# A graph-convolution and expert layer on eight cores: the first group of nodes multiplied in plain fp32, and a new order of work per group

## What was changed

- **Group 0** isn't split. TensorE multiplies `adj_raw` and `z_raw` as they are, in plain fp32: 8 matmuls of 512 columns (`native`) in place of 24. The splits of group 0 on ScalarE, VectorE and GpSimd are gone, x2's and x's first. 17 warm-up matmuls in place of 14.
- **Chunks 2 and 3** now come in halves (`CUT` = 4); the ring of eight `adj_hi` buffers starts at chunk 2.
- **Per group:** ScalarE makes both high parts of adj ahead of the normalising. VectorE has low of chunk 2g, shift(g), low of chunk 2g+1, x2's high part of g+1, moments(g+1), eps for g+1, z_lo(g). GpSimd has x2's low part of g, then the power for g. TensorE takes v=1, then v=0's products that need no `z_lo`, then those that do.
- **Group 7's** first half of rows goes chunk by chunk, both branches each, and waits for `z_lo` of the group at its start.
- **eps** is added by VectorE (a `tensor_scalar`), in the tail too.
- **Constants** are loaded behind all chunks, and each has a semaphore of its own. `first_hi` and `sel` move into ScalarE's tail, `first_lo` behind `x_bias` on GpSimd; `brow_ext` and `w_ext`'s fixed columns are made by GpSimd, `scale` by VectorE at the end of the first stage.
- **Tail:** `wT`, `sel`, `brow_ext` and `w_ext` have 128 rows or columns, padded with zeros, where they had 14.

```diff
 CW = 2
 SPLIT_RING = 8
 LAST = 2
-CUT = 2
-AHEAD = 2
-WARM_UP = 14
+CUT = 4
+NATIVE = 2
+WARM_UP = 17
 LN_EPS = 1e-5
...
-        sel = sb("sel", [WROWS, 2 * P], F32R)
+        sel = sb("sel", [P, 2 * P], F32R)
...
-        brow_ext = sb("brow_ext", [WROWS, P], F32R)
+        brow_part = sb("brow_part", [WROWS, P])
+        brow_ext = sb("brow_ext", [P, P], F32R)
         scale = sb("scale", [P, 2])
...
             load_x2(0)
-            for g in range(XG):
+            load_chunk(0)
+            load_chunk(1)
+            load_x2(1)
+            load_x(1)
+            for g in range(1, XG):
                 load_chunk(CPG * g)
-                if g == 0:
-                    load_chunk(1)
-                if g + 1 < XG:
-                    load_x(g + 1)
-                if g > 0:
-                    load_chunk(CPG * g + 1)
+                load_chunk(CPG * g + 1)
                 if g + 1 < XG:
                     load_x2(g + 1)
-                if g == XG // 2 - 1:
-                    sp.dma_start(cst[:], consts).then_inc(const_landed, 16)
-                    sp.dma_start(bcol[:], bias_cols).then_inc(const_landed, 16)
-                    sp.dma_start(bbc[:], bias_bc.partition_broadcast(P)).then_inc(const_landed, 16)
-                    sp.dma_start(brow[:], bias_rows).then_inc(const_landed, 16)
+                    load_x(g + 1)
+            sp.dma_start(bbc[:], bias_bc.partition_broadcast(P)).then_inc(bias_bc_landed, 16)
+            sp.dma_start(bcol[:], bias_cols).then_inc(bias_cols_landed, 16)
             sp.dma_start(w_plain[:], weights).then_inc(weights_landed, 16)
-            sp.dma_start(w_exp2[:], w_exp2_in).then_inc(weights_landed, 16)
...
-            pool.wait_ge(eps_ready, 2)
-
-            def plus_eps(slot, ts, stats_sem, var_sem, k):
-                pool.wait_ge(stats_sem, k)
-                nc.gpsimd.tensor_tensor(var[:, slot, ts], mv[:, slot, ts, 1], eps[:, ts], ALU.add
-                                        ).then_inc(var_sem, 1)
+            nc.gpsimd.memset(mhalf[:], -0.5).then_inc(mhalf_ready, 1)
+            nc.gpsimd.memset(w_ext[:, :, 0:3 * NEXP].bitcast(F32), 0.0).then_inc(w_ext_ready, 1)
+            nc.gpsimd.memset(w_ext[:, :, 3 * NEXP:WROWS].bitcast(F32), 1.0).then_inc(w_ext_ready, 1)
+            nc.gpsimd.memset(w_ext[:, :, WROWS:P].bitcast(F32), 0.0).then_inc(w_ext_ready, 1)
+            nc.gpsimd.memset(brow_ext[:].bitcast(F32), 0.0).then_inc(brow_step, 1)
+            pool.wait_ge(mhalf_ready, 1)
             def inverse_std(slot, ts, var_sem, rstd_sem, k):
@@ -350,32 +349,44 @@
                                         z_hi[:, 1, node_group(g), :].bitcast(F32), ALU.subtract
                                         ).then_inc(x2_lo_pool, 1)
-            def inverse_stds(g):
-                plus_eps(g, slice(0, T), ln_stats, rstd_step, g + 1)
-                inverse_std(g, slice(0, T), rstd_step, rstd_ready, g + 1)
-
-            for g in range(AHEAD):
-                inverse_stds(g)
+            inverse_std(0, slice(0, T), var_ready, rstd_ready, 1)
             for g in range(1, XG):
                 split_x2(g)
-                if g + 1 < XG:
-                    inverse_stds(g + 1)
-            pool.wait_ge(first_hi_ready, 1)
-            nc.gpsimd.tensor_tensor(first_lo[:], w_plain[:, W_FIRST * P:W_COLS], first_hi[:].bitcast(F32),
-                                    ALU.subtract).then_inc(pool_setup, 1)
...
-            act.wait_ge(x2_landed[0], 16)
-            nc.scalar.activation(z_hi[:, 1, node_group(0), :], x2_slot(0), ACT.Copy).then_inc(x2_hi_first, 1)
-            split_chunk(0)
-            normalise_x(0, range(HALF_T, T))
-            split_z(0, range(HALF_T, T))
-            split_chunk(1)
+            normalise_x(0, range(HALF_T, T), z_act_first)
             for g in range(1, XG):
                 split_chunk(CPG * g)
-                normalise_x(g, range(T))
-                split_z(g, range(T))
                 split_chunk(CPG * g + 1)
-                if g == XG - 3:
-                    act.wait_ge(const_landed, 64)
-                    nc.scalar.activation(sel[:], cst[0:WROWS, C_SEL:C_LOWER], ACT.Copy
-                                         ).then_inc(act_setup, 1)
...
+            def plus_eps(slot, ts, stats_sem, var_sem, k):
+                dve.wait_ge(stats_sem, k)
+                nc.vector.tensor_scalar(var[:, slot, ts], mv[:, slot, ts, 1], LN_EPS, None, ALU.add
+                                        ).then_inc(var_sem, 1)
...
             for g in range(1, XG):
+                split_chunk(CPG * g)
                 x_shift(g)
-                split_chunk(CPG * g)
-                if g + 1 < XG:
-                    x_moments(g + 1)
-                split_z(g, range(T), z_hi_act, g + 1)
                 split_chunk(CPG * g + 1)
                 if g + 1 < XG:
                     split_x2(g + 1)
-                if g == XG - 3:
-                    setup()
+                    x_moments(g + 1)
+                split_z(g)
+            scales()
...
+            def native(c, v, k):
+                pe.wait_ge(cut_landed[c] if k == 0 else adj_landed[c], 16)
+                return nc.tensor.matmul(agg[v], z_raw[:, v, CW * c + k, :], by_rows(adj_raw[:, c], k),
+                                        start=c == 0 and k == 0, stop=False)
...
+            pe.wait_ge(x2_landed[0], 16)
+            native(0, 1, 0)
+            pe.wait_ge(z_dve_first, 1)
+            native(0, 0, 0)
+            native(0, 1, 1)
+            native(1, 1, 0)
+            native(1, 1, 1)
+            native(0, 0, 1)
+            pe.wait_ge(z_act_first, 1)
+            native(1, 0, 0)
+            native(1, 0, 1)
+
+            for g in range(1, XG - LAST // CPG):
+                nodes = [(c, k) for c in range(CPG * g, CPG * (g + 1)) for k in range(CW)]
+                pe.wait_ge(x2_hi_ready, g)
+                for c, k in nodes:
+                    if c < CUT or k == 0:
+                        pe.wait_ge(adj_hi_ready, ready(c, k))
+                    high(agg[1], c, 1, k, everything)
+                    if (c, k) == nodes[0]:
+                        pe.wait_ge(*x2_lo_signal(g))
+                    low_z(agg[1], c, 1, k, everything)
+                    if c < CUT or k == 0:
+                        pe.wait_ge(adj_lo_ready, ready(c, k))
+                    low_adj(agg[1], c, 1, k, everything)
+                pe.wait_ge(z_hi_act, g)
+                for c, k in nodes:
+                    high(agg[0], c, 0, k, everything)
+                    low_adj(agg[0], c, 0, k, everything)
+                pe.wait_ge(z_lo_ready, g)
+                for c, k in nodes:
+                    ins = low_z(agg[0], c, 0, k, everything)
+                    if k == CW - 1:
+                        ins.then_inc(adj_used, 1)
+
...
+            for c in range(CHUNKS - LAST, CHUNKS):
+                pe.wait_ge(*x2_lo_signal(c // CPG))
+                pe.wait_ge(adj_lo_ready, ready(c))
+                pe.wait_ge(z_lo_ready, z_lo_count(c))
                 for v in (1, 0):
-                    for c in chunks:
-                        if v == 0:
```

237 lines of the change are left out of this document (116 added, 121 removed).

## What the kernel has to compute

```python
def conv(x, a, eps, W, b):
    ax = a @ x
    h = ax + (1.0 + eps[0]) * ax
    for i in range(3):
        h = relu(h @ W[i].T + b[i])
    return h
out1 = conv(layernorm(x), adj, eps1, W1, b1)
out2 = conv(x2, adj, eps2, W2, b2)
x = x + concatenate((out1, out2), axis=1) @ Wm.T + bm
h = layernorm(x)                       # then: a shared MLP of three layers,
gates = softmax(h @ gW + gb)           # and four experts of three layers each,
# of which each row takes the two with the largest gates,
# weighted by a softmax over those two gates
x = x + shared(h) + weighted_sum_of_two_experts(h)
```

## Where the time went without the edit

| | us |
|---|---|
| median of 3 runs (lowest, highest) | 92.46 (92.01, 92.61) |
| the profiled execution, its time | 92.36 |
| its span on the slowest core, core 2 | 90.6 |
| spans of the other cores | 88.4 to 90.5 |
| core 2 busy: TensorE, VectorE, ScalarE, GpSimd | 74.5, 59.4, 48.4, 31.0 |
| all transfers, 14.78 MB: share of the 16 DMA engines | 55.1% |

### Profiler output for the unedited kernel

The page is one execution under the profiler, slowest core; times in us unless marked ns, Lnnn a source line. Parts: engine busy times, 40 slices in busy tenths (PEclk is TensorE's granted clock), DMA queues, the critical chain, the costliest instruction groups (busy, mean ns, idle before and its releaser), DMA issues.

```text
span 90.5 us, 1182 instructions; the slowest of 8 cores (88.4 to 90.6 us)
## 1 busy us (share of the span) xinstructions
PE 74.5 (82%) x372; PEld 55.8 (62%) x372; DVE 59.4 (66%) x192; ACT 48.4 (53%) x93; POOL 31.0 (34%) x35
## 2 busy tenths in 40 slices
PE   4950779274999999959959939999999997999980
PEld 1310358043888888648648638899994693956760
DVE  1450994989989815979899994623556678473330
ACT  6023914496969409846934969505224358593200
POOL 1050006536969750393561267490003030000000
PEclk9999999999999999999999999999999999999997
DMA  1979999999979999999999610000000000000011
GB/s 33 244 124 296 287 331 334 289 357 245 318 187 202 215 345 360 333 290 322 318 344 346 228 50 0 0 7 0 0 0 0 0 0 0 4 0 7 0 58 58
DMA packets 6610, 14.78 MB, mean 163 GB/s; under 512 B 1342, under 2 KB 1996, under 8 KB 6476
## 3 DMA queue, kind: packets, MB, share of 16 engines
q1 hardware_dynamic: 6604, 14.71, 55.1%
...
HBM read 14.45 MB, written 0.26 MB: 162 GB/s over the span
## 4 chain that ended last, share of the span: by engine, by line
PE 36%; SPq 18%; DMA 18%; DVE 11%; ACT 5%; POOL 4%; issue 4%; POOLq 1%; ACTq 0%
DMA adj_raw<-in_adj_dram 18%; PE banks L765 6%; PE banks L771 5%; PE banks L768 5%; PE banks L913 4%; SPq L299 4%; DVE adj_lo L490 4%; PE banks L816 4%; SPq L288 4%; ACT adj_hi L391 4%; SPq L291 3%; POOL rstd L344 3%; PE banks L880 3%; SPq L317 2%; PE banks L830 2%
## 5 line engine op out<-in xcount | busy, mean ns | idle before, releaser
L765 PE MATMUL banks<-adj_hi,z_hi 128*128 128x512 f32 (+1 forms) x72 | 27.7, 385 | 10.8 <-DVE adj_lo L490 7.2
L771 PE MATMUL banks<-adj_lo,z_hi 128*128 128x512 f32 (+1 forms) x72 | 26.6, 370 | 0.5 <-DVE adj_lo L490 0.5
L768 PE MATMUL banks<-adj_hi,z_lo 128*128 128x512 f32 (+1 forms) x72 | 26.4, 367 | 0.0
L490 DVE TENSOR_TENSOR adj_lo<-adj_raw,adj_hi 128x1024 fp32r<-128x1024 f32 (+1 forms) x18 | 19.7, 1102 | 7.1 <-ACT adj_hi L391 7.0
L765 PEld LDWEIGHTS banks<-adj_hi,z_hi 128*128 128x128 f32 x72 | 13.5, 188 | 15.9 <-DVE adj_lo L490 9.3
L391 ACT ACTIVATE adj_hi<-adj_raw 128x1024 fp32r<-128x1024 f32 (+1 forms) x18 | 16.8, 954 | 8.7 <-DMA adj_raw<-in_adj_dram 8.7
L397 ACT ACTIVATE z_raw<-z_raw,shift,rstd 128x128 f32<-128x128 f32 x30 | 12.5, 486 | 9.2 <-DVE shift L527 9.2
L338 POOL TENSOR_TENSOR var<-mv,eps 128x4 f32<-128x4 f32 (+1 forms) x10 | 4.8, 479 | 36.8 <-DVE mv L502 36.8
L771 PEld LDWEIGHTS banks<-adj_lo,z_hi 128*128 128x128 f32 x72 | 13.5, 188 | 3.6 <-DVE adj_lo L490 1.3
L430 ACT ACTIVATE work<-banks,bcol 128x256 f32<-128x256 f32 x22 | 9.7, 476 | 9.8 <-PE banks L816 6.5
L768 PEld LDWEIGHTS banks<-adj_hi,z_lo 128*128 128x128 f32 x72 | 13.6, 188 | 2.1
...
## 6 DMA issues: line engine op xcount, KB each, us to landing
...
z_raw<-in_x_dram SPq DMA_DIRECT2D x16, 256.0 KB, 14.1
...
x_bias<-in_own_x_dram SPq DMA_DIRECT2D x1, 256.0 KB, 17.5
...
w_exp<-in_w_exp_dram SPq DMA_DIRECT2D x1, 128.0 KB, 17.5
```

The source lines that it names most:

```text
L490: nc.vector.tensor_tensor(adj_lo[:, c, cols], adj_raw[:, c, cols], adj_hi[:, c % SPLIT_RING, cols].bitcast(F32), ALU.subtract).then_inc(ad ...
L765: nc.tensor.matmul(dst, zh, ah, start=start, stop=False)
L768: nc.tensor.matmul(dst, zl, ah, start=False, stop=False)
L771: return nc.tensor.matmul(dst, zh, al, start=False, stop=stop)
```

## Measured

The kernel now needs 5.5% less time.

The changed kernel takes 87.22 us as the median of 4 runs (86.86 to 87.37), where the kernel before, run beside it, took 92.44: a ratio of 0.945 (95% interval 0.941 to 0.949). The prediction was 84.2, in a range of 82.8 to 88.8. So the gain is there, 5.2 us in place of 8.2. The profiled execution took 87.28, its slowest core is core 5 with a span of 85.5 us.

The account below looks back on a forecast made before the run. TensorE bounds from group 2 on, VectorE and transfers close behind; group 7 starts at 49.2, not 57.80. Span 90.6 - 8.6 + 0.3 (tail) = 82.3, with 1.8 around it 84.1, forecast 84.2 us; range 82.8 to 88.8.

Parts of the forecast that it names:

- the sum's own ends: Whole kernel: 83.6 to 86.6 us around 84.2, from the ends of group 7's start and of the tail.
- the prediction's signs of being wrong: TensorE's clock low anywhere behind group 0, shift waiting for the power, or chunk 15 landing after 46.
- The wait for z_hi in group 1: TensorE in group 1, after v=1 is done at 17.5: a wait of 1.2 us for z_hi.
- The slow stretch: Transfers between chunks 2 and 8, 198 GB/s from 25 to 30: 4.4 us lost, taken as the constants' cost.
- My 322: Transfer rate in GB/s, mean of 327, 334 and 304, giving 4.88 us per group and chunk 15 at 45.1.
- the bound of 51.0 for group 7: Late end of group 7's start, with transfers at 304 GB/s; 49.2 was the value taken.
- 4.1 us on ScalarE behind chunk 15: Ahead of group 7: ScalarE's copy 1.06 and normalising 2.3, then VectorE's z_lo 0.7, ending at 49.2.
- the tail at +0.3: Behind group 7's start: small changes in the tail add 0.3 us, between 0 and 0.9; padding 0 to 0.1.
- Rival 1: TensorE's clock falls on one core, about five microseconds at half speed, losing 2.6 us: 86.8; chance 0.22.
- Rival 2: The slow transfer stretch isn't the constants'; the 4.4 us stay, group 7 starts at 53.6: 88.5 us; chance 0.10.
- Rival 3: GpSimd's power comes late, shift waits 1.0 us per group and VectorE becomes the bound: 89.3 us; chance 0.09.
- Rival 4: Slower than before: plain fp32 products don't raise TensorE's clock, 1.2 GHz for long; 97 us with 25 us; chance 0.04.

Follow-up runs that it names:

- e1_nopad: The changed kernel with the four padded operands of the tail back at 14 rows or columns; 87.49 us, 0.958 of the kernel before.
- e2_constmid: The changed kernel with the four constants loaded in the middle again, behind group 3's chunks; 88.91 us, 0.982 of the kernel before.

## Looking back

### Why the prediction was right, and where it was wrong

**Right.** The time lies in the stated range, but above the 83.6 to 86.6 that the sum's own ends gave, and two of the prediction's signs of being wrong came: TensorE's clock was low behind group 0, and chunk 15 landed after 46, at 47.0 to 48.1 where it was waited for. That the number is not further off is luck in part, as the last error below took back 1.5 us. What held, by core 5: a plain product costs 0.87, group 0 takes 7.1 (from 8.37 and not from 6.5, as it waited for chunk 0, but then without the pauses forecast), group 1 starts at 14.91 (14.6 forecast), group 2 at 21.80 (21.5), TensorE is ready for group 7 at 49.6 (48.9). The wait for z_hi in group 1 is 0.6 to 1.0 (1.2). The slow stretch goes with the constants. Group 7's start is set by its z_lo.

**Wrong: the rate of the transfers.** The failed step is "13 chunks and 12 loads of x and x2 are 9.96 MB, 30.9 us at 322 GB/s: chunk 15 lands at 45.1". By the same rate chunk 13 would land at 40.2, one group of 4.88 earlier. It landed at 43.22, and these 3.0 us are nearly all of the 3.15 by which group 7 starts late, 52.35 in place of 49.2. From chunk 5 (21.23) to chunk 13 (43.22) four groups of 1.573 MB took 22.0 us: 286 GB/s, 5.50 us per group. The windows from 20 to 45 show 306 GB/s moved. So there are two terms in it: 306 for 322, and bytes that moved before their turn. By 43.22 the windows add up to about 12.0 MB, and up to chunk 13 only 11.0 are due. The Trainium skill, in DMA: Bandwidth & Descriptors, section Why a DMA increments its semaphore by 16 and not by 1, says that the engines of one transfer finish independently and that it has landed only when all have. The 1.0 MB could come from that; no run here isolates it. My 322 was a mean of windows, and only its end of 304 came from two landings; the bound of 51.0 for group 7 was thus the better value and still 1.35 short.

**Wrong: what stands between the landing and z_lo.** I added 4.1 us on ScalarE behind chunk 15. On core 5 chunk 15 was never waited for; the path goes from chunk 13 through VectorE's whole group, with shift behind a low part, and ScalarE waited 0.60 for shift. It costs the same (9.0 us from chunk 13 on, forecast 9.0), so the number didn't suffer. The other cores wait 0.2 to 0.7 for chunk 15, at 47.0 to 48.1, and on six of them the path is the forecast one, from chunk 15 through ScalarE: on core 0 it landed at 48.09 and z_lo ended 4.16 later. The starts of z_lo are 5.3 to 6.1 us apart up to group 6 on core 5 (4.7 to 6.7 over all cores), not 4.9 to 5.5, as VectorE too waits for the chunks.

**Wrong: the tail, which had two errors of opposite sign.** I put the padding at 0 to 0.1 and the tail at +0.3. On core 2, where the clock stays up, group 7's start to the end is 31.6 us in place of 32.8 before. The sum stands at -1.2. Without the padding it is 33.2 (e1_nopad), 0.4 above 32.8, so the other terms were right at 0.3, and the padding is the mis-sized one: -1.5 or so, as 14-row products next to 128-row ones cost 0.17 us per change. On core 5 it is 33.15, just what I forecast, because the clock gives 1.5 back. From span to span: 82.3 forecast, + 3.15 for the start of group 7, + 1.5 for the clock, - 1.5 for the tail, 85.5.

**The rivals.** Rival 1, TensorE's clock on one core: its mechanism came true, on six cores of the profiled execution and at least one of every other, though behind the wait ahead of group 7 and not in group 1, and at 1.5 us, not 2.6. Rival 2 is refuted by e2_constmid. Rival 3 is refuted by the rows of GpSimd: the power takes 1.38, less than the 1.7 forecast, and from group 2 on shift never waits for it (0.30 in group 1, on two cores). The prediction's reason against it held: the power gets through once z_lo, begun 0.17 before it, is over. By the rule of the Trainium skill (SBUF: State Buffer, section Who interferes with whom) the one of the two engines that comes first holds the shared ports for its whole instruction, so z_lo the power, and then the power the low part. The trace agrees with the first, 1.38 in place of 1.01, and disagrees with the second: the low part beside the power takes 1.22, as it does without it. Rival 4 has nothing for it: the clock is 1.00 throughout the plain products.

**Where the gain came from.** Two parts carry it: the constants' place, 2.0 to 2.4 us alone and 1.7 to 4.4 as the last step, and the padding, 1.1. The plain products and the order carry nothing measurable here, since each moves TensorE's readiness, and z_lo of group 7 isn't earlier for it; with x2's products first both are worth something, largely by the clock at the start. About 1 us of the sum is not assigned: the two parts alone would give 88.2 (89.26 - 1.1), or 0.964 as a ratio, and with both others undone there are 87.03 and 0.952. The loads' new order, the halves of chunks 2 and 3, eps and the moved setup weren't tried by themselves.
